# Second attention: first weights and tokens loaded ahead of the tables, operand fills shared with GpSimd, q and k projected without a copy of h

## The chip, the cores and the metric

The kernel runs on one core of a Trainium2 chip. The metric is the device time of one execution in microseconds (us), as the median of several. The engines are TensorE (PE; its weight loads are PEld), VectorE (DVE), ScalarE (ACT), GpSimd (POOL) and SyncE (SP), which issues the DMAs. A line such as L1046 is line 1046 of the kernel before.

## The reference, cut to what matters

Four layers one after the other on 4 x 1024 tokens of width 128; after each the residual is added and a layer norm taken. The change is in the third, an attention with 16 heads of 64 and four persistent key and value vectors a head:

```python
h = rms_norm(x, norm_weight)
qkv = h @ w_qkv.T
q, k, v = jnp.split(qkv, 3, axis=-1)      # each to (b, heads, n, 64)
q = apply_rope(q)
k = apply_rope(k)
k = jnp.concatenate([pm, k], axis=2)      # pm: 4 persistent vectors a head
v = jnp.concatenate([pm, v], axis=2)
scores = jnp.einsum('bhid,bhjd->bhij', q, k) * scale
attn = jax.nn.softmax(jnp.where(causal, scores, min), axis=-1)
out = jnp.einsum('bhij,bhjd->bhid', attn, v)
return out.transpose(0, 2, 1, 3).reshape(b, n, 1024) @ w_out.T
```

## The kernel before, in words

`program` runs the stages one after the other; each is a block (`nc.Block()`) in which every engine has an instruction stream of its own, ordered by semaphores, and a block ends when all engines have ended theirs. `swiglu` leaves the normalised tokens, transposed, in the SBUF tensor `hT` (128 features x 4096 tokens). Then `attention1` runs, then the mixture of experts, `moe`.

`attention1` has two blocks. The first, `prep`, from L893, fills what stays the same. SP loads the tables: rope (1024 KB), the persistent keys (twice 16 KB) and values (16 KB) and the output weights `wo` (512 KB), and waits for them (L896 to L903). GpSimd makes three masks (L908 to L919). VectorE fills the constant parts of the operands (L923 to L944). These exist in two buffers, p = 0 and 1, for two heads each: `kHH` and `kL1` (keys with their rounding error apart), `q2`, `v` and `hb`. For each buffer it fills the edges of `hb` and `v` (L926, L927), and for each head five pieces: the 124 columns behind the keys of `kHH` and `kL1` (L929, L930), the other half of `q2` with 1024 columns (L931), the other half of `kL1` with 1152 (L932), and in it a row of ones (L935), which waits for the fill before it. Then it splits the persistent keys into two parts, `pmp` (L936 to L944), for which it waits for SP's loads.

The second block works on 32 pairs of heads: 4 batches of 8 pairs, pair n in buffer n % 2. `pairs` (L951) writes out the first turn of two pairs, loops over 14 turns (`Fori`, L963), and writes out the last turn. In the loop n is a register, so that whatever depends on it is worked out by an engine's sequencer as it runs. While pair n's scores and maxima are made, the exps and products of pair n - 1 run and q, k and v of pair n + 1 are projected. The order on each engine is written out by hand by step m: `QK_AT` puts the projections of q and k at steps 1 and 2, `SCORES_AT` the scores at 3 to 12, and so on.

SP's `load_w` (L980) brings pair n's weights into `w[p]` (192 KB, L985) and copies the batch's 1024 tokens from `hT` into `hb[p]` (512 KB, L986), behind NPM = 4 empty columns; both add to `w_ready[p]`. In the loop it runs two pairs ahead; for pairs 0 and 1 it is the first thing that SP does in the block (L1018). TensorE's `proj_qk` (L1042) waits for both:

```python
pe.wait_ge(w_ready[p], n // 2 * 32 + 32)
s = sa_use(n * 2 + t + 1)
for c in range(2):
    last = nc.tensor.matmul(s[:, c * CH:(c + 1) * CH], w[p][:, t, :],
                            hb[p][:, NPM + c * CH:NPM + (c + 1) * CH], start=True, stop=True)
```

`proj_v` (L1050, matmuls L1055) projects v from `hb`, whose four empty columns shift the tokens against the blocks. From the projection of q or k ScalarE makes a copy (`raw`, L1248), SP swaps its rows by DMA (`swapped`, L997), VectorE multiplies with rope (`cosine` L1302, `sine` L1306) and adds (`roped` L1314), and ScalarE and GpSimd make the operands of the scores. `proj_out` (L1143) takes its weights from `wo` at a place that depends on n.

Of the kernel before, what the change touches and what calls it, by code (L numbers as in the profile page):

```python
# [15 lines left out]
F32 = mybir.dt.float32  # L16
# [5 lines left out]
B, S, D = 4, 1024, 128  # L22
# [767 lines left out]
def attention1(nc, d, k, hT, x_tok):  # L790
# [68 lines left out]
    with ExitStack() as ctx:  # L859
# [17 lines left out]
        rec, ones, oT = two("recip", [P, CH]), sb("ones", [P, HD1]), two("oT", [P, CH])  # L877
        idb, maskq, maskk = sb("ident_bf", [P, P], BF16), sb("mask_qk", [P, P], BF16), sb("mask_kq", [P, P + 2 * NPM], BF16)
        sa, stp, po = pt("scores", [P, S]), pt("scoresT", [P, CH]), pt("outT", [P, CH])
        w_ready = [sem("w_ready0"), sem("w_ready1")]  # L880
        m_row = [sem("m_row0"), sem("m_row1")]
        rope_loaded, pm_loaded, wo_loaded = sem("rope_loaded"), sem("pm_loaded"), sem("wo_loaded")
        set_done, parts_done = sem("set_done"), sem("parts_done")
# [1 line left out]
        rope_done, stack_done, ql_done, kl_done = sem("rope_done"), sem("stack_done"), sem("ql_done"), sem("kl_done")  # L885
        m_done, pv_done, add_done = sem("m_done"), sem("pv_done"), sem("add_done")
        ln_done, rec_done, oT_done, pm_done = sem("ln_done"), sem("rec_done"), sem("oT_done"), sem("pm_done")
        vpm_done = sem("vpm_done")
        raw_done, cos_done, sin_done = sem("raw_done"), sem("cos_done"), [sem("sin_done0"), sem("sin_done1")]
        swap_done = [sem("swap_done0"), sem("swap_done1")]  # L890

# [1 line left out]
        with nc.Block() as prep:  # L893
            @prep.sync
            def _(sp):
                sp.dma_start(rope[:], d["rope"]).then_inc(rope_loaded, 16)  # L896
                for h in range(2):
                    sp.dma_start(pm32[rows(h), :, :], d["pm_kT"]).then_inc(pm_loaded, 16)
                sp.dma_start(pmv[:], d["pm_v"]).then_inc(pm_loaded, 16)
                sp.dma_start(wo[:], d["attn_wT"]).then_inc(wo_loaded, 16)  # L900
                sp.wait_ge(rope_loaded, 16)
                sp.wait_ge(wo_loaded, 16)
                sp.wait_ge(pm_loaded, 48)  # L903

            @prep.gpsimd
            def _(pool):
                for t in (maskq, maskk):
                    nc.gpsimd.memset(t[:], 0.0)  # L908
                nc.gpsimd.memset(idb[:], 0.0).then_inc(set_done, 1)
                pool.wait_ge(set_done, 1)  # L910
                nc.gpsimd.affine_select(out=idb[:], in_=idb[:], compare_op=ALU.not_equal, fill=1.0, base=0,
                                        pattern=[[-1, P]], channel_multiplier=1)

                nc.gpsimd.affine_select(out=maskq[:], in_=maskq[:], compare_op=ALU.is_ge, fill=NEG, base=0,
                                        pattern=[[-1, P]], channel_multiplier=1)

                for a, width in ((0, P), (P + NPM, NPM)):
                    nc.gpsimd.affine_select(out=maskk[:, a:a + width], in_=maskk[:, a:a + width], compare_op=ALU.is_ge, fill=NEG,
                                            base=0, pattern=[[1, width]], channel_multiplier=-1)  # L919

            @prep.vector
            def _(dve):
                nc.vector.memset(ones[:], 1.0)  # L923
                n = 0
                for p in range(2):
                    nc.vector.memset(hb[p][:, 0:NPM], 0.0)  # L926
                    nc.vector.memset(v[p][:, NI, :, :], 0.0)  # L927
                    for h in range(2):
                        nc.vector.memset(kHH[p][h][:, S + NPM:KW].bitcast(F32), 0.0)  # L929
                        nc.vector.memset(kL1[p][h][rows(h), S + NPM:KW].bitcast(F32), 0.0)  # L930
                        nc.vector.memset(q2[p][h][other(h), :].bitcast(F32), 0.0)  # L931
                        nc.vector.memset(kL1[p][h][other(h), :].bitcast(F32), 0.0).then_inc(parts_done, 1)  # L932
                        n += 1
                        dve.wait_ge(parts_done, n)
                        nc.vector.memset(kL1[p][h][mrow(h):mrow(h) + 1, :].bitcast(F32), 1.0)  # L935
# [42 lines left out]
        def _(sp):  # L978
            st = Ring(TURNS - 1, ST_USES)

            def load_w(n, p):
                pair, tokens = now(sp, n % NP1), now(sp, n // NP1 * S)

                wait_if(sp, ql_done, n * 2 - 2 if not isinstance(n, int) or n >= 2 else 0)
                sp.dma_start(w[p][:], d["qkv_wT"][bass.ds(pair, 1)].rearrange("o q a b -> (o q) a b")).then_inc(w_ready[p], 16)  # L985
                sp.dma_start(hb[p][:, NPM:NPM + S], hT[:, bass.ds(tokens, S)]).then_inc(w_ready[p], 16)  # L986

            def row_out(h, p):
                use, _ = st.next()
# [25 lines left out]
                if before is not None:  # L1015
                    st.next()

            for p in range(2):  # L1018
                load_w(p, p)
            for t in range(2):  # L1020
                swapped(0, t)
            pairs(sp, body, (st,))
# [2 lines left out]
        def _(pe):  # L1025
# [14 lines left out]
                return stp[r], use  # L1040

            def proj_qk(n, p, t):  # L1042
                pe.wait_ge(w_ready[p], n // 2 * 32 + 32)
                s = sa_use(n * 2 + t + 1)
                for c in range(2):
                    last = nc.tensor.matmul(s[:, c * CH:(c + 1) * CH], w[p][:, t, :],  # L1046
                                            hb[p][:, NPM + c * CH:NPM + (c + 1) * CH], start=True, stop=True)
                last.then_inc(sa_full, 1)

            def proj_v(n, p, between):  # L1050
                s = sa_use()
                for t in range(NI):
                    if t == TC:
                        between()
# [86 lines left out]
                last.then_inc(st_full, 1)  # L1141

            def proj_out(n, c):  # L1143
                pe.wait_ge(oT_done, n * 2 + c + 1)
                s = sa_use()
                for t in range(TC):
# [144 lines left out]
        def _(dve):  # L1291
# [5 lines left out]
                return sa[r], sav.next()[0]  # L1297

            def cosine(n, t):

                dve.wait_ge(swap_done[t], n * 32 + 32)
                nc.vector.tensor_tensor(t1[t][:], t1[t][:], rope[:, 0, :], ALU.mult).then_inc(cos_done, 1)  # L1302
# [120 lines left out]
        def _(pool):  # L1423
# [12 lines left out]
                                            ALU.subtract).then_inc(kl_done, 1)  # L1436

            def pm_values(n, p):

                wait_if(pool, kl_done, n * 2)  # L1440
                pool.wait_ge(sa_free, sav.count())
# [372 lines left out]
```

## Time and profile before

| what | us |
|---|---|
| median of 3 runs | 2861.44 |
| the runs | 2861.38 to 2861.46 |
| profiled execution, its own time | 2862.6 |
| its span, first to last instruction | 2860.8 |

The profile shows one execution. Times in its rows count from the span's start. In a timeline row stand start, length, engine, line, operation, output <- inputs, shape and count, and in brackets the engine's idle time before it with what ended it. A `q` behind an engine marks its sequencer. The granted clock of TensorE stands as a share of 2.4 GHz; it has two levels, 1.2 and 2.4.

### The profile page before, as it was taken

The numbers are of one execution on the slowest core, as the hardware profiler recorded it, in microseconds if no ns is written. First come the engines' busy times: TensorE is split into PE (matmuls) and PEld (weight loads), VectorE is DVE, ScalarE is ACT, GpSimd is POOL, SyncE is SP. The second block draws the span as 40 slices with busy tenths as digits, with TensorE's granted clock in tenths as the row PEclk, the third lists the DMA queues.
The fourth block names the chain that finished last, engine by engine and source line by source line (L and its number), as shares of the span: only waits on it lengthen the run. The fifth ranks groups of instructions, "written<-read, shape, count | busy, mean of one in ns | idle before, by whom it ended". The sixth has DMA issues, their size and how long they took to land. (4 is left out here: it accounts for less than half of the span.)

```text
span 2860.8 us, 46653 instructions
## 1 busy us (share of the span) xinstructions
PE 2557.6 (89%) x14656; PEld 1446.9 (51%) x14656; DVE 2094.4 (73%) x3468; ACT 1685.8 (59%) x2780; POOL 335.1 (12%) x512
## 2 busy tenths in 40 slices
PE   4788888888785579999999999999999969999998
PEld 2111111111553345555555555555555548888888
DVE  5999999999665668888888888888888832222232
ACT  2799999999331145556655566556665534444443
POOL 0000000000332211111110111101111100000000
PEclk7899999999887879999999999999999989999999
DMA  5411011100000011111110101111111010000000
GB/s 158 96 34 31 20 33 33 33 16 1 2 8 9 23 75 51 43 43 40 50 50 35 50 40 50 46 39 50 40 50 43 8 67 5 5 5 5 5 5 8
DMA packets 48231, 100.04 MB, mean 35 GB/s; under 512 B 7005, under 2 KB 24550, under 8 KB 47626
## 3 DMA queue, kind: packets, MB, share of 16 engines
q1 hardware_dynamic: 48138, 98.80, 10.9%
q8 instruction: 58, 0.95, 0.1%
q14 instruction: 35, 0.29, 0.0%
HBM read 37.70 MB, written 10.49 MB: 17 GB/s over the span
## 5 line engine op out<-in xcount | busy, mean ns | idle before, releaser
L357 DVE TENSOR_REDUCE s_neg_max<-s_scores 128x1 f32<-128x1024 f32 x512 | 598.5, 1215 | 41.3 <-PE s_scores L298 33.9
L382 ACT ACTIVATE s_exps<-s_scores,s_neg_max 128x1024 f32<-128x1024 f32 x512 | 568.3, 1112 | 64.2 <-DVE s_neg_max L357 61.2
L1224 ACT ACTIVATE s_exps<-s_scoresT 128x512 f32<-128x512 f32 (+3 forms) x640 | 279.5, 467 | 282.0 <-PE s_scoresT L1103 130.8
L1328 DVE TENSOR_REDUCE s_max<-s_scores 128x1 f32<-128x132 f32 (+7 forms) x512 | 367.4, 754 | 52.9 <-PE s_scores L1076 49.9
L298 PE MATMUL s_scores<-s_q_stack,s_k_stack 96*128 96x512 bf16 x1024 | 317.3, 397 | 86.6 <-ACT s_exps L382 49.2
L1368 DVE TENSOR_TENSOR s_exp_sum<-s_exp_sum,s_exps 128x1024 f32<-128x1024 f32 (+4 forms) x384 | 314.9, 820 | 76.1 <-PE s_outT L1125 65.1
L1601 ACT ACTIVATE s_hT<-s_ps_h,s_b 128x512 f32<-128x512 f32 x288 | 193.0, 688 | 226.9 <-PE s_ps_h L1534 226.1
L1099 PE MATMUL s_scoresT<-s_q,s_kHH 128*128 128x512 f32 (+3 forms) x768 | 322.2, 420 | 2.9
L312 PE MATMUL s_post_acc<-s_exps,s_v_scaled 128*32 128x512 f32 x2048 | 279.8, 620 | 22.5 <-ACT post L372 21.8
L1688 DVE SCALAR_TENSOR_TENSOR s_acc<-s_ps_o,s_gates,s_acc 128x128 f32<-128x128 f32 x256 | 72.1, 345 | 302.7 <-PE s_ps_o L1547 302.7
L298 PEld LDWEIGHTS s_scores<-s_q_stack,s_k_stack 96*128 96x128 bf16 x1024 | 61.4, 98 | 432.4 <-ACT s_exps L382 381.0
L1547 PE MATMUL s_ps_o<-s_w,s_hT 128*128 128x128 f32 x2304 | 274.9, 276 | 0.0
L1547 PEld LDWEIGHTS s_ps_o<-s_w,s_hT 128*128 128x128 f32 x2304 | 268.5, 192 | 8.5
L1100 PE MATMUL s_scoresT<-s_q,s_kL 128*128 128x512 f32 (+3 forms) x768 | 266.7, 347 | 0.0
L1099 PEld LDWEIGHTS s_scoresT<-s_q,s_kHH 128*128 128x128 f32 x768 | 146.4, 191 | 231.5 <-issue 129.8
L1125 PE MATMUL s_outT<-s_exps,s_v 128*64 128x512 f32 (+3 forms) x1280 | 255.8, 487 | 0.0
L1072 PE MATMUL s_scores<-s_kHH,s_q 128*128 128x512 f32 (+3 forms) x768 | 233.3, 387 | 6.2 <-DVE s_max L1328 4.8
L1072 PEld LDWEIGHTS s_scores<-s_kHH,s_q 128*128 128x128 f32 x768 | 137.8, 198 | 37.3 <-issue 21.0
L1046 PE MATMUL s_scores<-s_h_batch,s_w 128*128 128x512 f32 x256 | 127.0, 620 | 29.9 <-DMA s_h_batch<-hT 22.9
L1435 POOL TENSOR_TENSOR s_kL<-s_qk,s_kHH 64x1024 fp32r<-64x1024 f32 x64 | 151.5, 2368 | 5.1
L1100 PEld LDWEIGHTS s_scoresT<-s_q,s_kL 128*128 128x128 f32 x768 | 145.8, 190 | 6.3 <-issue 0.2
L1204 ACT ACTIVATE s_q<-s_qk 64x1024 fp32r<-64x1024 f32 x128 | 134.8, 1053 | 9.5 <-DVE s_qk L1314 7.0
(194 smaller groups left out, 3741.4 us busy)
## 6 DMA issues: line engine op xcount, KB each, us to landing
s_t_sin<-s_t_cos SPq DMA_DIRECT2D x128, 256.0 KB, 2.3
s_h_batch<-hT SPq DMA_DIRECT2D x32, 512.0 KB, 3.3
s_q_stack<-q_parts SPq DMA_DIRECT2D x48, 192.0 KB
s_k_stack<-k_parts SPq DMA_DIRECT2D x48, 192.0 KB
s_w<-qkv_wT SPq DMA_DIRECT2D x32, 192.0 KB, 2.4
k_parts<-s_qk_parts SPq DMA_DIRECT2D x40, 128.0 KB, 2.4
q_parts<-s_qk_parts SPq DMA_DIRECT2D x24, 128.0 KB, 2.4
s_w<-w1T SPq DMA_DIRECT2D x1, 2304.0 KB, 8.6
```

What stands on the lines that cost most here:

```text
L298: last = nc.tensor.matmul(ps[n % RING][:, half * CH:(half + 1) * CH], ks[p][:, h, (u % QG) * P:(u % QG + 1) * P], qs[p][:, h, half * CH:(h ...
L312: last = nc.tensor.matmul(po[32 * h:32 * h + 32, half * CH:(half + 1) * CH], vz[:, u % RING, h, :], e[:, u % RING, h, half * CH:(half + 1) ...
L357: nc.vector.tensor_reduce(nm[:, u % RING, h:h + 1], ps[n % RING][:], AX, ALU.max, negate=True).then_inc(max_ready, 1)
L382: nc.scalar.activation(e[:, u % RING, h, :], ps[n % RING][:], ACT.Exp, bias=nm[:, u % RING, h:h + 1], accum_out=den[:, u % RING, h:h + 1]) ...
L1072: last = nc.tensor.matmul(s[:, col + a:col + b], qi, kHH[p][h][:, first + a:first + b], start=True, stop=(b < keys))
L1099: nc.tensor.matmul(s[:, 0:n_q], kHH[p][h][:, keys], q1[p][h][:, at], start=True, stop=False)
L1100: last = nc.tensor.matmul(s[:, 0:n_q], kL1[p][h][:, keys], q2[p][h][:, at], start=False, stop=not diag)
L1125: last = nc.tensor.matmul(po[c][rows(h), qs], v[p][:, j, h, :], e_of[:, h, 0:n_q], start=(j == 0), stop=not tail, skip_group_check=True)
L1224: nc.scalar.activation(out[:, 0:n_q], stp[r][:, 0:n_q], ACT.Exp, scale=SCALE).then_inc(st_free, 1)
L1328: last = nc.vector.tensor_reduce(dst, src, AX, ALU.max)
L1368: nc.vector.tensor_tensor(esum[c][:, :, to], esum[c][:, :, to], e[RANK[m] % EB][:, :, of], ALU.add).then_inc(add_done, 1)
L1547: last = nc.tensor.matmul(ps_o[r][:, t, :], hT[r][:, f, tok], w2[:, e, f, :], start=(e > 0 and f == 0), stop=(f == NF - 1))
```

## The change

SP issues the weights and tokens of pairs 0 and 1 first thing in the `prep` block, ahead of the tables; the second block no longer issues them. SP's waits for the tables go; in their place VectorE waits for rope at the first `cosine`, TensorE for the output weights at the first `proj_out`, and GpSimd for the persistent vectors at the first `pm_values`. GpSimd fills the five pieces of each head of buffer 1, each waiting for the one before; VectorE keeps those of buffer 0. The tokens get a semaphore of their own, `hb_ready`, for which only `proj_v` waits. `proj_qk` reads its tokens from `hT`, at a place that depends on n.

```diff
@@ prep, SP
+                for p in range(2):
+                    sp.dma_start(w[p][:], d["qkv_wT"][p:p + 1].rearrange("o q a b -> (o q) a b")).then_inc(w_ready[p], 16)
+                    sp.dma_start(hb[p][:, NPM:NPM + S], hT[:, 0:S]).then_inc(hb_ready[p], 16)
                 sp.dma_start(rope[:], d["rope"]).then_inc(rope_loaded, 16)
...
                 sp.dma_start(wo[:], d["attn_wT"]).then_inc(wo_loaded, 16)
-                sp.wait_ge(rope_loaded, 16)
-                sp.wait_ge(wo_loaded, 16)
-                sp.wait_ge(pm_loaded, 48)
@@ prep, GpSimd
                 for t in (maskq, maskk):
                     nc.gpsimd.memset(t[:], 0.0)
+                n = 0
+                for h in range(2):
+                    for t, value in ((kHH[1][h][:, S + NPM:KW], 0.0), (kL1[1][h][rows(h), S + NPM:KW], 0.0),
+                                     (q2[1][h][other(h), :], 0.0), (kL1[1][h][other(h), :], 0.0),
+                                     (kL1[1][h][mrow(h):mrow(h) + 1, :], 1.0)):
+                        wait_if(pool, zero_done, n)
+                        nc.gpsimd.memset(t.bitcast(F32), value).then_inc(zero_done, 1)
+                        n += 1
+                pool.wait_ge(zero_done, n)
                 nc.gpsimd.memset(idb[:], 0.0).then_inc(set_done, 1)
@@ prep, VectorE
                 for p in range(2):
                     nc.vector.memset(hb[p][:, 0:NPM], 0.0)
                     nc.vector.memset(v[p][:, NI, :, :], 0.0)
+                for p in range(1):
                     for h in range(2):
@@ load_w
-                sp.dma_start(hb[p][:, NPM:NPM + S], hT[:, bass.ds(tokens, S)]).then_inc(w_ready[p], 16)
+                sp.dma_start(hb[p][:, NPM:NPM + S], hT[:, bass.ds(tokens, S)]).then_inc(hb_ready[p], 16)
@@ second block, SP
-            for p in range(2):
-                load_w(p, p)
@@ proj_qk, proj_v
-                pe.wait_ge(w_ready[p], n // 2 * 32 + 32)
+                pe.wait_ge(w_ready[p], n // 2 * 16 + 16)
                 s = sa_use(n * 2 + t + 1)
+                tokens = now(pe, n // NP1 * S)
...
-                                            hb[p][:, NPM + c * CH:NPM + (c + 1) * CH], start=True, stop=True)
+                                            hT[:, bass.ds(tokens + c * CH, CH)], start=True, stop=True)
...
             def proj_v(n, p, between):
                 s = sa_use()
+                pe.wait_ge(hb_ready[p], n // 2 * 16 + 16)
@@ proj_out, cosine, pm_values
+                if isinstance(n, int) and n == 0:
+                    pe.wait_ge(wo_loaded, 16)
...
+                if isinstance(n, int) and n == 0:
+                    dve.wait_ge(rope_loaded, 16)
...
+                if isinstance(n, int) and n == 0:
+                    pool.wait_ge(pm_loaded, 48)
```

## Rows read from the trace of the kernel before

**Rows 1.** The page's first line.

```profile
span 2860.8 us, 46653 instructions
```

**Rows 2.** Windows: us; PE, PEld, DVE, ACT, POOL busy (instructions); PEclk, DMA share, GB/s.

```profile
983.00:1001.00 18.00, 0.00 (x0) 0.00 (x0) 14.27 (x31) 0.00 (x0) 1.44 (x7) 0.50 0.26 91
...
1005.00:1008.20 3.20, 3.18 (x4) 1.51 (x5) 0.00 (x0) 0.00 (x0) 0.00 (x0) 0.51 0.49 195
...
1028.60:1049.10 20.50, 15.55 (x52) 10.61 (x53) 18.35 (x25) 1.77 (x4) 0.00 (x0) 0.50 0.10 36
...
1100.00:2200.00 1100.00, 1091.18 (x6167) 634.63 (x6166) 953.57 (x1269) 655.57 (x1102) 165.68 (x189) 1.00 0.11 44
```

**Rows 3.** Timeline of TensorE, the second block's first matmuls.

```profile
1005.02 5.24 PE L1046 MATMUL s_scores<-s_h_batch,s_w 128*128 128x512 f32 x8 [22.91 <-DMA s_h_batch<-hT]
```

**Rows 4.** Timeline of VectorE in the preparing block.

```profile
983.34 0.16 DVE L929 MEMSET s_kHH<- 128x124 f32 x1
...
983.88 0.91 DVE L931 MEMSET s_q<- 64x1024 f32 x1 [0.25 <-issue]
...
991.59 0.16 DVE L929 MEMSET s_kHH<- 128x124 f32 x1
...
999.69 0.17 DVE L936 MEMSET s_pm_parts<- 128x128 f32 x1
```

**Rows 5.** Timeline of SP's queue, first issues of the two blocks.

```profile
983.00 0.33 SPq L896 DMA_DIRECT2D s_rope<-rope  x1
...
1001.02 0.33 SPq L985 DMA_DIRECT2D s_w<-qkv_wT  x1
...
1002.60 0.78 SPq L986 DMA_DIRECT2D s_h_batch<-hT  x1
```

**Rows 6.** SP's longest wait in the preparing block; rope and first tokens, issue to landing.

```profile
SPq L903 <- DMA s_out_w<-attn_wT: 4.2, 1, 4.2
...
s_rope<-rope SPq DMA_DIRECT2D x1, 1024.0 KB, 5.0
...
DMA to landing us min/median/max: 3.6/4.1/4.6
```

**Rows 7.** Timeline of GpSimd: earlier fills, a step waiting for its last, and its preparing block.

```profile
66.32 0.20 POOL L398 MEMSET ident<- 128x128 f32 x1
66.46 0.42 POOL L399 MEMSET s_v_scaled<- 128x384 f32 x1
...
974.95 0.21 POOL L91 TENSOR_TENSOR s_ve<-s_mv,eps 128x4 f32<-128x4 f32 x1 [1.49 <-DVE s_mv L85]
975.24 1.01 POOL L93 TENSOR_TENSOR s_rstd<-s_ve,mhalf 128x4 f32<-128x4 f32 x1
...
983.31 0.20 POOL L909 MEMSET s_ident_bf<- 128x128 bf16 x1
...
983.92 0.29 POOL L914 TENSOR_SCALAR_AFFINE_SELECT s_mask_qk<-s_mask_qk 128x128 bf16<-128x128 bf16 x1
984.16 0.44 POOL L918 TENSOR_SCALAR_AFFINE_SELECT s_mask_kq<-s_mask_kq 128x128 bf16<-128x128 bf16 x2
```

**Rows 8.** Lines' register operations (ns min/median/max, first and last start), and weight loads about one.

```profile
L986 SPq FUSED_REGOPS  x28: 94/99/106, 1120.4 to 2199.4; - x28
...
L1147 PEldq FUSED_REGOPS  x28: 94/94/108, 1090.0 to 2169.2; - x28
...
L1043 PEldq FUSED_REGOPS  x1: 92/92/92, 1528.8 to 1528.8; - x1
...
1528.78 0.19 PEld L1099 LDWEIGHTS s_scoresT<-s_q,s_kHH 128*128 128x128 f32 x1 [0.21 <-ACT s_exp_sum L1224]
...
1529.24 0.31 PEld L1046 LDWEIGHTS s_scores<-s_h_batch,s_w 128*128 128x128 f32 x2
```

**Rows 9.** TensorE by lines, 1100 to 2200: busy us, mean ns, idle before and its releaser.

```profile
L1147 PE MATMUL s_scores<-s_out_w,s_oT 128*128 x440 | 60.9, 281 | 4.3 <-DVE s_v L1330 2.9
...
L1055 PE MATMUL s_scores<-s_w,s_h_batch 128*128 128x128 f32 x432 | 58.3, 281 | 0.0
```

More of the change, by code:

```diff
@@ L879, in attention1 @@
         sa, stp, po = pt("scores", [P, S]), pt("scoresT", [P, CH]), pt("outT", [P, CH])
-        w_ready = [sem("w_ready0"), sem("w_ready1")]
+        w_ready, hb_ready = [sem("w_ready0"), sem("w_ready1")], [sem("hb_ready0"), sem("hb_ready1")]
         m_row = [sem("m_row0"), sem("m_row1")]
@@ L887, in attention1 @@
         ln_done, rec_done, oT_done, pm_done = sem("ln_done"), sem("rec_done"), sem("oT_done"), sem("pm_done")
-        vpm_done = sem("vpm_done")
+        vpm_done, zero_done = sem("vpm_done"), sem("zero_done")
         raw_done, cos_done, sin_done = sem("raw_done"), sem("cos_done"), [sem("sin_done0"), sem("sin_done1")]
```

## The prediction

> **What bounds the kernel now.** I read the page's slices first, then the windows of the second attention, then single rows of its start. The profiled execution took 2862.6 us, of which 2860.8 us is the span [rows 1]; the median of the three runs is 2861.44, so the sum below is made against a run that is 1.2 us above it. The change touches one stage only. In the loop of that stage TensorE is busy 1091 of 1100 us at 2.4 GHz, while VectorE is busy 954 [rows 2]: there TensorE sets the time, and only what makes TensorE wait can lengthen or shorten it. Ahead of the loop TensorE does nothing for 22.9 us: its first projection starts at 1005.02, and the row says that it waited for the DMA of h_batch [rows 3]. That label names only the last link. Until 1001 us the preparing block runs, in which TensorE has no work at all and DMA is busy a quarter of the time [rows 2]; the block ends when its slowest engine ends. That is VectorE, which fills operands without a pause: the fills of buffer 0 from 983.34, those of buffer 1 from 991.59, the fill of the persistent parts at 999.69 [rows 4]. SP issued its tables from 983.00 on and was held by its own waits only 4.2 us, until about 989.8 [rows 5, 6]. So two things stand one behind the other in front of the first matmul: VectorE's fills, then, at 1001.02, the loads that the next block issues [rows 5]. Nothing else was going on meanwhile, so what either loses is lost by the whole chain behind it.
>
> **Part 1, fills shared with GpSimd.** The ten fills of buffer 1 leave VectorE. VectorE still fills the edges of h_batch and v of buffer 1, now ahead of buffer 0's fills: moved, not removed. The part removed is 999.69 - 991.59 = 8.1 us [rows 4]; with it the last part of the block would run from 991.6 and the block would end near 992.9, where it ended near 1001.0. GpSimd has to be done by then. No row shows its fills of this size, so I scale: 128 columns take 0.20 us and 384 take 0.42 [rows 7], that is 0.86 ns a column. Each head has two of 124 columns (0.20 each), one of 1024 (0.97) and two of 1152 (1.08 each): 3.53 us, twice 7.06. Each fill waits for the one before it; a GpSimd step that waits for GpSimd's last one starts 975.24 - 974.95 - 0.21 = 0.08 us behind it [rows 7], ten times 0.8. The fills start at 983.31, where the identity's fill now stands, and are done at 991.2; 0.08 later comes what now runs from 983.31 to 984.60 (1.29 us [rows 7]). GpSimd is done at 992.6, just ahead of VectorE. This is the closest race of the change. Lower end: nothing lost. Upper end: the spacing of the two small fills (66.46 - 66.32 = 0.14 us for 128 columns [rows 7]) gives 1.09 ns a column and some 0.4 us more a head, and waits twice as long 0.8 us more: 1.6 us in all, so 1.3 us behind VectorE. I take 0, since VectorE's own rows of the same sizes (0.91 us for 1024 columns [rows 4]) are in line with the scaled ones. The Trainium skill (Perfetto Trace Analysis, GPSIMD Engine Instruction) holds GpSimd's reported spans to be unreliable and says to time by start-to-start spacing; by that rule GpSimd ends at 993.3 and the sum is 0.4 us smaller.
>
> **Part 2, first loads ahead of the tables.** Weights and tokens of both buffers are issued at 983.0 and not at 1001.02. The first matmul then no longer waits from the block's start at 1001.02 to 1005.02: 4.0 us [rows 3, 5]. What hides the loads is the fill work: they took until 1002.60 + 4.6 = 1007.2 for all four [rows 5, 6], 6.2 us, so they land by 989.2, 3.7 us before the block ends. If the fills were nothing, these loads would be the bound again. The four issues take 2.4 us of SP's queue, and the five table issues behind them start that much later. Who waits for them: VectorE wants the persistent vectors in front of its last part, at 991.8. Their bytes stand behind 1.4 MB and the 1 MB of rope. At best rope, issued at 985.4, lands 5.0 us later [rows 6], 990.4; at worst nothing overlaps, 983.0 + 6.2 + 5.0 = 994.2. So 0 to 2.4 us; I take 0, as the loads' issue and transfer overlap in the rows of now. The new wait for rope stands in front of the first cosine, and behind it all of VectorE; but the cosine comes behind the first projection, more than 3.2 us of matmuls from about 993.0 on [rows 2], a copy by ScalarE and a DMA, and rope lands by 994.2 at the latest. The output weights are wanted two pairs later, the persistent values by GpSimd after VectorE had them. SP's three waits are gone and nobody depended on them except through the new ones: nothing.
>
> **Part 3, q and k projected from hT.** The matmuls keep shape and count; what is added is TensorE's address. In the two outer turns it is a constant. In the loop, 28 pairs with two calls each, TensorE's sequencer has to work it out. The nearest rows: the value of the same expression costs SP 99 ns once a pair, and TensorE has two such operations a pair already, 92 ns for the value of its wait and 94 for the output weights' address [rows 8]. I expect two a call at most, and one wait more (the tokens' semaphore) for the values' projection. Are they on the path? The operation for the wait runs at 1528.8, right behind a wait that ended 1528.78, and the projection's first weight load at 1529.24 [rows 8]: the sequencer is 0.46 us ahead, 0.09 of it used. Two operations of 94 ns fit. So 0. The other end is that all are exposed: 28 x (4 x 0.094 + 0.05) = 12.0 us. I take 0, because TensorE's matmuls with such an address, the output projections, take 281 ns like the values' projection with a fixed one, and of the 4.3 us of idle time in front of them in 1100 most is put down to VectorE [rows 9].
>
> **Clock.** TensorE starts cold either way: its first 3.2 us ran at 1.2 GHz, and so did most of 1028.6 to 1049.1 [rows 2]. Work moves against the rises and falls of the granted clock; a rise 3.2 us earlier or later is worth 1.6 us. Several such places lie in the start and in the stages behind; I take 0 and allow 4 us either way.
>
> **Sum.** -8.1 - 4.0 + 0 + 0 = -12.1 us: 2862.6 becomes 2850.5 for the profiled execution, and the median of 2861.44 becomes **2849.3 us** (-0.42%). What is late next is VectorE's chain of rotary steps, which only moves with the first projection.
>
> **Rivals.** *TensorE's sequencer becomes the bound (slower).* If every one of the eight matmul passes of a pair's projections works out its own address, on the path, a pair pays 8 x 0.094 + 0.05 = 0.80 us and 28 pairs 22.5: 2871.8. For it: TensorE has no slack in the loop [rows 2]. Against it: one such operation serves all of a pair's output projections [rows 8], and the lead of 0.46 us. It decides from 0.43 us a pair on (12.1 / 28). Half-way cases, with 0.23 to 0.64 us a pair, end near 2856 to 2867, mostly within the bound of no difference.
>
> *GpSimd and VectorE can't fill at the same time.* Then the fills are only handed over, the block ends near 1001 as now, and Part 2 alone is left: 2857.4. For it: both write the same memory. Against it: GpSimd's select at 983.92 took 0.29 us and the next started at 984.16, under a VectorE fill that ran from 983.88 for 0.91 us [rows 4, 7]. The Trainium skill (SBUF — State Buffer, Two separate sides) says that the two engines share a port pair as an exclusive lock in certain modes, the loser fully blocked; by that rule, did it hold for fills, the time is this rival's, and the trace does not show such a block.
>
> *The tables become the wait.* The preparing block doesn't end earlier by as much as VectorE saves, because the vectors land late: 2.4 us at most, 2851.7; inside the range.
>
> **Numbers.** A measurement of this kernel can tell about 0.2%, 5.7 us, from no change. The forecast, its small terms and the clock included, 0.80, all of it faster by more than that. Fills that block each other 0.06 and half-way exposure 0.09: no difference. The sequencer as the bound 0.05: slower. The range goes from 2845.3 (forecast and 4 us of clock) to 2857.5, which takes in the late tables, a late GpSimd, the blocked fills and the lower half of the half-way cases.
>
> **What would show it.** Right: VectorE's persistent fill near 991.6, the next block near 992.9, the first projection at once behind it and without a DMA wait, near 993.0; the loop's pairs as long as now; the sequencer's new operations with no new idle time in front of the projection. Wrong: GpSimd's last select later than 993.5 (Part 1); VectorE idle in front of the cast of the persistent vectors (Part 2); a longer pair with TensorE waiting for its own sequencer (Part 3); a different share of half clock behind 1050 (clock).

## The result, and the profile after

The changed kernel took 2843.33 us as the median of eight runs (2837.31 to 2852.95), beside 2861.24 us of the kernel before (2858.22 to 2861.46; in other comparisons its executions lay anywhere from 2851 to 2866): a ratio of 0.9942, interval 0.9928 to 0.9956, or 16.6 us less (12.6 to 20.6). Forecast were 12.1 us less, and no less than 2845.3 us. Compared once more on another chip it came to 0.9962 (0.9947 to 0.9976), 10.9 us less. The profiled execution took 2842.15 us with a span of 2839.9, against 2862.6 and 2860.8 [rows 1].

First the place of the change. VectorE's first fill in the preparing block of the kernel before, from which distances are counted below, and then the timeline of VectorE in the same block of the changed kernel:

```profile
983.10 0.11 DVE L923 MEMSET s_ones<- 128x64 f32 x1 [2.15 <-PEq L629]
```

```profile
981.45 0.11 DVE L932 MEMSET s_ones<- 128x64 f32 x1 [2.16 <-PEq L629]
...
985.88 0.16 DVE L939 MEMSET s_kHH<- 128x124 f32 x1
...
989.93 0.17 DVE L946 MEMSET s_pm_parts<- 128x128 f32 x1
991.75 0.20 DVE L949 CAST s_pm_parts<-s_pm 128x64 fp32r<-128x64 f32 x1 [1.65 <-DMA s_pm_v_all<-pm_v]
```

The ten fills of buffer 1 are gone (the row at 985.88 is the second head of buffer 0); the fill of the persistent parts comes 8.48 us behind the block's first fill, where it came 16.6 behind it (983.10 to 999.69 [rows 4]). Behind it stands a new wait, 1.65 us for the persistent vectors. The same stretch of GpSimd:

```profile
982.17 0.95 POOL L915 MEMSET s_q<- 64x1024 f32 x1
983.17 2.16 POOL L915 MEMSET s_kL<- 64x1152 f32 x2
985.39 0.21 POOL L915 MEMSET s_kHH<- 128x124 f32 x1
...
990.00 0.44 POOL L927 TENSOR_SCALAR_AFFINE_SELECT s_mask_kq<-s_mask_kq 128x128 bf16<-128x128 bf16 x2
```

A fill of 1024 columns takes 0.95 us and one of 1152 takes 1.08; VectorE beside it takes the same 8.1 us for a buffer as before, so neither blocks the other. GpSimd ends at 990.44, 9.0 us behind the block's first fill. SP's queue, and TensorE's first projection:

```profile
981.35 0.33 SPq L897 DMA_DIRECT2D s_w<-qkv_wT  x1
...
982.99 0.80 SPq L898 DMA_DIRECT2D s_h_batch<-hT  x1
983.83 0.62 SPq L899 DMA_DIRECT2D s_rope<-rope  x1
984.49 1.84 SPq L901 DMA_DIRECT2D s_pm<-pm_kT  x2
986.37 0.87 SPq L902 DMA_DIRECT2D s_pm_v_all<-pm_v  x1
```

```profile
992.92 5.27 PE L1055 MATMUL s_scores<-hT,s_w 128*128 128x512 f32 x8 [12.46 <-PEq L893]
```

The projection waits for the block's end (PEq L893) and for no DMA. It starts 11.48 us behind the block's first fill; before it was 21.92 (983.10 to 1005.02 [rows 3]).

The loop. The window that answers to the last of [rows 2] (us; PE, PEld, DVE, ACT, POOL busy; clock, DMA share, GB/s), and from the views of two lines their register operations (ns min/median/max, first and last start), to be held against [rows 8]:

```profile
1100.00:2200.00 1100.00, 1090.69 (x6173) 634.76 (x6172) 952.44 (x1267) 653.76 (x1099) 166.19 (x190) 1.00 0.12 44
```

```profile
L1055 PEldq FUSED_REGOPS  x56: 56/77/98, 1077.4 to 2156.8; - x56
...
L1159 PEldq FUSED_REGOPS  x28: 89/92/103, 1078.0 to 2157.4; - x28
```

The address of the tokens is worked out 56 times, once a call, in 56 to 98 ns; the last output projection of the loop starts 1079.4 us behind the first, before 1079.2 [rows 8]. So no cost of the address is to be seen.

These stages account for half of the difference. Stage by stage the profiled executions differ by -1.65 us ahead of the block's first fill, where nothing was changed, -10.44 to the first projection, +0.3 from there to the end of the attention, -0.1 to the mixture's first result, and **-8.95 in the mixture of experts**, in which no line was edited. The mixture's loop (`for i in range(2)` written out, then `Fori(2, 4)`, L1502 before, L1518 after) has two rounds. What TensorE does at the turn from the first to the second, before (the last transposes of one round, then the first matmuls of the next):

```profile
2655.69 0.60 PE L1568 MATMUL s_ps_t<-ident,s_gates 128*9 128x128 f32 x4
2658.23 0.50 PE L1532 MATMUL s_ps_h<-s_x_high,s_w_high 128*128 128x512 f32 x1 [1.94 <-issue]
2658.57 0.39 PE L1533 MATMUL s_ps_h<-s_x_low,s_w_high 128*128 128x512 f32 x1
2661.03 0.80 PE L1534 MATMUL s_ps_h<-s_x_high,s_w_low 128*128 128x512 f32 x1 [2.08 <-issue]
2661.62 0.63 PE L1532 MATMUL s_ps_h<-s_x_high,s_w_high 128*128 128x512 f32 x1
```

and after:

```profile
2645.41 0.60 PE L1584 MATMUL s_ps_t<-ident,s_gates 128*9 128x128 f32 x4
2645.76 0.47 PE L1548 MATMUL s_ps_h<-s_x_high,s_w_high 128*128 128x512 f32 x1
2646.08 0.40 PE L1549 MATMUL s_ps_h<-s_x_low,s_w_high 128*128 128x512 f32 x1
```

Before, TensorE stood still twice, for 1.94 and 2.08 us, and waited for nothing but its own issue; then a matmul of 512 columns took 0.63 us instead of 0.39, with a granted clock of 0.50 from 2661 to 2664, the lower level. After, nothing of it. The branch that closes the loop, in the views of its line (first before, then after):

```profile
L1502 PEldq COMPARE_BRANCH  x2: 82/1854/3627, 2654.2 to 2791.0; - x2
```

```profile
L1518 PEldq COMPARE_BRANCH  x2: 76/144/211, 2644.0 to 2770.1; - x2
```

The first of the two is taken, the second leaves the loop. The taken one took 3627 ns before and 211 after. And in the view of DMA queues (packets, MB, share of 16 engines), for the 132 us from 2650 to 2782 before, queue q8 moved

```profile
q8 instruction: 9, 0.15, 0.5%
```

while the same view of after, for the 122 us from 2640 to 2762, has no q8. The first of the nine starts at 2655.2, while the branch is held (2654.2 to 2657.8), the second at 2658.6, just ahead of the second pause.

Over the whole run it is 58 packets before and 49 after. 0.80 MB over 49 packets is 16 KB each. As built, TensorE's stream is 12,623 instructions of 64 bytes before and 12,633 after (six waits and four register operations more, ahead of the mixture): 49.3 packets. So after, each packet is fetched about once, and before, nine are fetched again in the second round. (The expectations below count 4533 and 4543, with each matmul of the program as one instruction; the ten are the same.)

Not all of the 8.95 us is the branch's. The chunk of 512 tokens behind the branch took 72.1 us, where a chunk without any disturbance takes 63.1. In the same chunk TensorE waits for VectorE's tokens, as it does in each chunk, and here the clock fell once more behind this wait (0.55 from 2676.9 to 2680.5):

```profile
2676.94 0.84 PE L1555 MATMUL s_ps_t<-ident,s_x 128*128 128x128 f32 x4 [1.81 <-DVE s_x L99]
2677.44 0.78 PE L1532 MATMUL s_ps_h<-s_x_high,s_w_high 128*128 128x512 f32 x1
2678.01 0.63 PE L1533 MATMUL s_ps_h<-s_x_low,s_w_high 128*128 128x512 f32 x1
```

Such a fall alone makes a chunk 64.7 us long, 1.6 more, behind quick branches too (see e9). The profile of before has two of them, that of after one. So of the 8.95 us some 7.4 belong to the branch (72.1 less 64.7) and 1.6 to one fall fewer.

### The profile page after: what moved, and what is told of

It is laid out like the page before. It is cut to its first block and busy times, and to the rows that moved or that the text cites. A ratio compares the mean times of both kernels' runs of the same rounds, so it can differ in the third digit from the quotient of the medians.

```text
span 2839.9 us, 46742 instructions
## 1 busy us (share of the span) xinstructions
PE 2549.1 (90%) x14656; PEld 1439.7 (51%) x14656; DVE 2088.7 (74%) x3458; ACT 1687.1 (59%) x2780; POOL 342.6 (12%) x522
## 5 line engine op out<-in xcount | busy, mean ns | idle before, releaser
L382 ACT ACTIVATE s_exps<-s_scores,s_neg_max 128x1024 f32<-128x1024 f32 x512 | 568.8, 1113 | 63.1 <-DVE s_neg_max L357 60.2
L1704 DVE SCALAR_TENSOR_TENSOR s_acc<-s_ps_o,s_gates,s_acc 128x128 f32<-128x128 f32 x256 | 72.1, 345 | 301.0 <-PE s_ps_o L1563 301.0
L1055 PE MATMUL s_scores<-hT,s_w 128*128 (+1 forms) x256 | 127.0, 620 | 19.5 <-PEq L893 12.5
```

Source lines behind the costliest of these rows:

```text
L382: nc.scalar.activation(e[:, u % RING, h, :], ps[n % RING][:], ACT.Exp, bias=nm[:, u % RING, h:h + 1], accum_out=den[:, u % RING, h:h + 1]) ...
```

## The experiments

**Theory:** the parts of the change are worth what the start shows, and the rest comes from the ten instructions, which move the mixture's loop to a place where its branch finds the loop's code at hand. **Rivals:** the gain in the mixture is scatter of the clock; or it follows from the change's work (less traffic, another order). All times are medians in us, each with its ratio to the kernel before on the same chip, whose median there was 2856.9 (e1 to e4), 2858.5 (e5 to e8), 2860.8 (e9 to e12) and 2861.6 (e13 to e16); a gain in us below is worked out from the ratio where it is set against before. "Start" is the time from the block's first fill to the first projection in the profiled execution, "branch" the taken branch of the mixture's loop on TensorE.

| run | us | ratio (interval) | start us | branch ns |
|---|---|---|---|---|
| before, profiled above | 2861.24 | 1 | 21.92 | 3627 |
| changed | 2843.33 | 0.9942 (0.9928, 0.9956) | 11.48 | 211 |
| e1 before, 10 instructions more | 2851.92 | 0.9978 (0.9966, 0.9991) | 21.98 | 211 |
| e2 Part 3 alone | 2856.43 | 0.9994 (0.9982, 1.0006) | 20.35 | 211 |
| e3 Part 1 alone | 2851.38 | 0.9982 (0.9968, 0.9995) | 14.46 | 3347 |
| e4 Part 2 alone | 2855.13 | 0.9996 (0.9986, 1.0007) | 17.95 | 3647 |
| e5 changed again | 2848.86 | 0.9962 (0.9947, 0.9976) | 12.67 | 211 |
| e6 changed, 246 more | 2858.66 | 0.9999 (0.9990, 1.0008) | 12.54 | 3322 |
| e7 vectors first | 2843.02 | 0.9942 (0.9927, 0.9957) | 9.87 | 211 |
| e8 Part 3 undone, padded | 2846.19 | 0.9954 (0.9939, 0.9969) | 12.01 | 211 |
| e9 before, later turn | 2839.32 | 0.9929 (0.9916, 0.9943) | 21.62 | 3607 |
| e10 e9, 10 more | 2833.26 | 0.9907 (0.9892, 0.9922) | 22.02 | 211 |
| e11 changed, later turn | 2829.09 | 0.9892 (0.9877, 0.9907) | 12.93 | 211 |
| e12 e7 and e11 | 2826.37 | 0.9884 (0.9868, 0.9899) | 9.87 | 211 |
| e13 Part 1, later turn | 2837.69 | 0.9916 (0.9903, 0.9930) | 14.46 | 3387 |
| e14 Part 2, later turn | 2837.51 | 0.9921 (0.9907, 0.9935) | 17.95 | 3327 |
| e15 Part 3, later turn | 2832.68 | 0.9897 (0.9881, 0.9913) | 20.46 | 211 |
| e16 e9 again | 2843.39 | 0.9936 (0.9922, 0.9949) | 21.78 | 3527 |
| e17 changed, 64 more (one execution) | 2845.18 | | 11.96 | 3407 |
| e18 before, 138 more (one execution) | 2860.65 | | 21.81 | 3562 |

**e1: the kernel before with ten instructions more**, waits that are already met, two to an instruction, in front of the mixture's first expert.

```diff
                 if not back:
+                    for _ in range(20):
+                        pe.wait_ge(wr_loaded, 16)
                     pe.wait_ge(w1l_done, 1)
```

> The kernel before, with ten instructions more in TensorE's stream: 20 waits for the router's weights, already met, two to an instruction, in the idle time ahead of the mixture of experts' first expert. It does the same work at the same times, and its TensorE stream is as long as that of the changed kernel (4543 instructions as built). Theory place (the 9 us that the changed kernel gains in the mixture of experts come from where the loop lies in TensorE's code): the branch back takes about 0.2 us, not 3.6, the chunk behind it 63 us, not 72, and the time falls by 8 to 10 us to about 2852. Theory clock (they come from work that starts 12 us earlier against the granted clock): branch and time as before, 2861.

Nothing of the change is in it, and it is 6.3 us faster (2.6 to 9.7), where 8 to 10 were expected. Its branch, and TensorE behind it:

```profile
L1502 PEldq COMPARE_BRANCH  x2: 76/144/211, 2654.2 to 2780.3; - x2
```

```profile
2655.94 0.47 PE L1532 MATMUL s_ps_h<-s_x_high,s_w_high 128*128 128x512 f32 x1
```

So neither rival is needed for the branch: the length of the stream does it.

**e2, e3, e4: one part alone.** e2 has the diff's `proj_qk`, `proj_v` and `load_w`; e3 the fills of GpSimd and VectorE's `range(1)`; e4 the loads first and the waits moved (tokens still on `w_ready`).

> Part 3 alone: q and k projected from hT, the tokens' semaphore apart; fills and loads as before. TensorE's stream has 4543 instructions too. First projection near 1005, 1228 us from the first values' copy to the last (the address is hidden). Theory place: a quick branch, 8 to 10 us less than before, about 2852. Theory clock: 2861. If the address is on the path: up to 12 us more than either.

> Part 1 alone: fills shared with GpSimd, loads and projections as before, TensorE's stream unchanged (4533). The persistent vectors land before VectorE is there, so the preparing block ends 8.1 us earlier and the loads' 4 us stay. Theory place: 2853, the slow branch stays. Theory clock: any value within 10 us below that, with a quick branch or none of the 9 us.

> Part 2 alone: the first loads ahead of the tables, SP's waits moved to the users; VectorE does all fills, projections from h_batch, TensorE's stream 4533. The loads' 4.0 us go, and the wait for the vectors is hidden behind the fills of both buffers: 2857. Theory place: the slow branch stays.

The first projections of the three, each from its timeline of TensorE:

```profile
1001.08 6.02 PE L1047 MATMUL s_scores<-hT,s_w 128*128 128x512 f32 x8 [21.34 <-DMA s_w<-qkv_wT]
```

```profile
996.99 3.78 PE L1056 MATMUL s_scores<-s_h_batch,s_w 128*128 128x512 f32 x4 [15.44 <-DMA s_h_batch<-hT]
```

```profile
996.95 5.53 PE L1044 MATMUL s_scores<-s_h_batch,s_w 128*128 128x512 f32 x8 [18.93 <-PEq L893]
```

Part 3 takes 1.57 us from the start, since the projection waits for the weights alone. Part 1 takes 7.46: VectorE is done 8.1 us earlier, and the loads behind the block, issued from 992.37, take 4.6 us instead of 4.0. Part 2 takes 3.97. The branch is quick in e2 alone, the only one of the three with the longer stream. The times are less clear than the rows: by their ratios e3 gained 5.1 us and e4 1.1, where 8.1 and 4.0 were expected, and e2 gained 1.7 us only, where its start and its branch promise 8. Its profiled execution, 2853.8 us, is 8.8 below that of before, though three waits in the mixture's chunks were followed by the lower clock in it, 1.6 us each (see e9); its ten runs reach from 2851.3 to 2859.5. e2 did not settle what the place is worth.

**e5: the changed kernel once more.**

> The changed kernel unchanged, once more, beside the three others: a second trace. Theory place: VectorE's wait for the vectors (1.65 us), the quick branch and the first projection 11.5 us behind the block's start are there again, as they belong to the program; what differs between its two traces lies in the granted clock. Theory clock: the branch or the first projection differ too.

The start and the branch come again, the time less so: five such drops of the clock in the profile where the first had one, and the vectors came later:

```profile
990.68 0.20 DVE L949 CAST s_pm_parts<-s_pm 128x64 fp32r<-128x64 f32 x1 [2.84 <-DMA s_pm_v_all<-pm_v]
```

**e6: 246 instructions more**, so that the stream is 256 longer than before's. Waits as in e1, 40, 140 and 312 in three places ahead of the mixture's loop.

> The changed kernel with 246 instructions more in TensorE's stream (492 waits for the router's weights, already met, two to an instruction), spread over TensorE's idle times ahead of the mixture of experts' first expert; the stream is then 256 instructions longer than that of the kernel before (4789 against 4533). Theory place, with the further assumption that a stretch of 256 instructions leaves the loop where it lay before in the pieces in which code is fetched: the slow branch is back, about 3.5 us, its chunk takes 69 to 72 us, and the time rises by 4 to 9 us against the changed kernel. Theory clock, or place without that assumption: quick branch, no rise.

The slow branch is back with all that belongs to it (and the start is unchanged):

```profile
L1518 PEldq COMPARE_BRANCH  x2: 83/1702/3322, 2648.1 to 2784.8; - x2
```

```profile
2651.70 0.49 PE L1548 MATMUL s_ps_h<-s_x_high,s_w_high 128*128 128x512 f32 x1 [1.56 <-issue]
2652.03 0.40 PE L1549 MATMUL s_ps_h<-s_x_low,s_w_high 128*128 128x512 f32 x1
2654.95 0.80 PE L1550 MATMUL s_ps_h<-s_x_high,s_w_low 128*128 128x512 f32 x1 [2.53 <-issue]
```

The added instructions cost some 8 us themselves ahead of the mixture's first result (53.2 us from the load of its weights instead of 45.0), so of the 9.8 us to e5 only the rest, under 2 us, can be the branch's, beside five falls of the clock in the profile of e5 and two in that of e6. What e6 shows is the place, by its rows, and not what it is worth.

**e7: the vectors first.** `pm` and `pm_v` are issued ahead of the weights and tokens.

```diff
+                for h in range(2):
+                    sp.dma_start(pm32[rows(h), :, :], d["pm_kT"]).then_inc(pm_loaded, 16)
+                sp.dma_start(pmv[:], d["pm_v"]).then_inc(pm_loaded, 16)
                 for p in range(2):
```

> The changed kernel with the persistent keys and values issued ahead of the weights and tokens; TensorE's stream is the same. VectorE no longer waits in front of the cast of the persistent vectors: the block ends 1.6 us earlier, with GpSimd done a little before VectorE, and the first projection comes 9.9 us behind the block's start, not 11.5. The time falls by 1.6 us against the changed kernel, too little to be seen in the times, but clear in the trace. If weights or tokens then land too late: a wait for the DMA in front of the first projection.

```profile
991.50 0.17 DVE L946 MEMSET s_pm_parts<- 128x128 f32 x1
991.70 0.20 DVE L949 CAST s_pm_parts<-s_pm 128x64 fp32r<-128x64 f32 x1
```

The wait is gone, and the start is 9.87 us, 12.05 less than before. In the median e7 is 5.8 us below e5 beside it, where 1.6 were expected; its profile has no fall of the clock in the mixture, that of e5 five.

**e8: the change without Part 3**, q and k projected from `hb` again, with eight waits to keep the length of the stream.

```diff
-                tokens = now(pe, n // NP1 * S)
...
-                                            hT[:, bass.ds(tokens + c * CH, CH)], start=True, stop=True)
+                                            hb[p][:, NPM + c * CH:NPM + (c + 1) * CH], start=True, stop=True)
```

> The changed kernel with Part 3 undone: q and k projected from h_batch, with a wait for the tokens, no address on TensorE; four waits already met ahead of the mixture of experts keep the stream at 4543 instructions. If the address costs nothing: 1228 us from the first values' copy to the last, the first projection 11.5 us behind the block's start, the quick branch, and the time of the changed kernel. If the address is on the path: shorter, by up to 12 us.

2.7 us less than e5 beside it: inside both intervals. So no worth of Part 3 in the loop and no cost is seen. The stretch from the first projection to the last output projection says the same: 1308.9 to 1310.2 us in the profiles without the address, 1309.2 to 1310.6 in those with it.

**e9 to e12: the later turn.** Early in each chunk of the mixture, TensorE waits for VectorE's normalised tokens of the next chunk, in the changed kernel until 2659.30:

```profile
2659.30 0.66 PE L1571 MATMUL s_ps_t<-ident,s_x 128*128 128x128 f32 x4 [1.81 <-DVE s_x L99]
```

Behind some of these waits the clock falls to 1.2 GHz (0.55 in the row of before above), behind others not, and with a fall the chunk takes 64.7 us instead of 63.1. To take this scatter away the four kernels make the turn one expert later (on TensorE alone):

```diff
-                        if front and e == 1:
+                        if front and e == 2:
                             x_turn(c, p)
```

> The kernel before, with the turn of the next chunk's tokens in the mixture of experts one expert later on TensorE (behind the first expert's second product, not ahead of it), when the layer norm is long done. The seven waits of 1.8 us for VectorE go, 12.6 us. Theory clock (the scatter of the times and the chunks of 64.7 us come from drops of the granted clock behind these waits): no more chunk at 1.6 us over its neighbours except behind the slow branch, and a smaller scatter. Theory place: the branch stays slow, 3.4 to 3.7 us, one chunk 6 to 9 us longer. About 2844.

> The kernel before with the later turn and with the ten instructions more in TensorE's stream. Theory place: quick branch, no long chunk; 6 to 9 us under the kernel with the later turn alone, now without the scatter. Theory clock alone: no difference between the two.

> The changed kernel with the later turn: quick branch, no drops in the chunks. The difference to the kernel before with the later turn is then that of place (6 to 9 us) and of the preparing block (10.4 less what VectorE's wait varies): 15 to 19 us; the difference to the one with ten instructions more is the preparing block alone, 9 to 10.5 us. About 2828.

> The changed kernel with the persistent vectors issued first and with the later turn: the version that should beat both. 1.6 to 2.8 us under the changed kernel with the later turn (VectorE's wait gone), first projection 9.9 us behind the block's start. About 2826.

In e11 the same transposes come without a wait:

```profile
2654.02 0.60 PE L1571 MATMUL s_ps_t<-ident,s_x 128*128 128x128 f32 x4
```

All chunks take 61.1 us, but for 68.4 in e9, the one behind the slow branch: there the place is worth 7.4 us in the profile and 6.1 in the medians. e11 missed: 4.2 us less than e10, where 9 to 10.5 were expected. The start is 9.1 us shorter in the profiles; in them 3.4 are lost ahead of the change, in stages that are the same in both: VectorE's first fill is at 977.05 in e10 and at 980.48 in e11. Over all kernels of this study that first fill lies anywhere from 976.98 to 983.84. And VectorE waited 3.10 us for the vectors. Whether the same holds in the other executions, on which the median rests, isn't shown. e12, the changed kernel with the vectors first and the later turn, is the fastest of all, 33 us below the kernel before by its ratio; most of that, 20 us in e9, is the later turn.

**e13 to e16: the parts alone with the later turn**, to settle what e2 and e11 left open.

> Part 1 alone, with the later turn of the mixture's tokens, so that the drops of the clock between its chunks are gone and the time scatters less; TensorE's stream is as long as that of before. Theory (parts add up, the mixture's place in the code is a term of its own): first projection about 14.5 us behind the preparing block's start instead of 22, slow back branch of 3.3 to 3.7 us stays, so 7.5 us less than the kernel of before with the later turn (e16 on the same chip). Rival (the start's gain is given back behind it): within 3 us of e16 although the start is shorter.

> Part 2 alone with the later turn; stream as long as that of before. Theory: 4.0 us less than e16, first projection at 18.0 us, slow back branch stays. Rival: within 1.5 us of e16.

> Part 3 alone with the later turn; stream ten instructions longer. Theory: the quick back branch of 0.2 us, first expert of the mixture as short as the others, so 6 us less than e16 for the place and 1.6 for the first projection, which waits for the weights alone: 7 to 8 us less in all. Rival (the longer stream is worth nothing by itself, as the time of the same edit without the later turn would have it, 2 us less than before): 1 to 3 us less than e16.

> The kernel before with the later turn, once more, on the chip of the three above, as what they are compared with. Expected near 2840 us with the slow back branch of 3.6 us, as in its first run (2839.3).

Less than e16: 5.7 us for Part 1 (7.5 expected), 5.9 for Part 2 (4.0), 10.7 for Part 3 with its longer stream (7 to 8). e16 itself is 4.1 us above e9, the same kernel, so each of these is good to some 4 us. The rival for Part 3, that the longer stream is worth nothing, falls: e15's mixture has all its chunks at 61.1 us, e16's has one of 68.1.

**e17, e18: places in between.** As built, the loop is 1780 instructions, 113,920 bytes, 6.95 packets of q8. It lies over seven blocks of 256 instructions or over eight.

> The changed kernel with 64 instructions more ahead of the mixture's loop (128 waits that are already met). Nothing else changes. The loop is 1780 of TensorE's instructions, 113,920 bytes, 6.95 of the 16,384-byte packets of queue q8, so over seven or eight such blocks according to where it begins. Theory 1 (it must lie in seven of them to come round without fetching, which leaves a margin of 12 instructions in 256): the branch is slow again, 3.3 to 3.7 us, q8 58 or 59 packets. Theory 2 (only a certain bad place, just short of the start of a block, is slow, most places are quick): 0.2 us and 49 or 50 packets.

> The kernel before with 138 instructions more ahead of the mixture's loop, that is 128 beyond the padded kernel whose branch was quick: half of the 256 that brought the slow branch back. Theory 1 (seven blocks needed): slow, 3.3 to 3.7 us, 58 or 59 packets. Theory 2 (most places are quick): 0.2 us, 49 or 50 packets.

Both are slow, with 58 packets each on q8:

```profile
L1518 PEldq COMPARE_BRANCH  x2: 83/1745/3407, 2645.2 to 2773.2; - x2
```

```profile
L1502 PEldq COMPARE_BRANCH  x2: 83/1822/3562, 2657.6 to 2789.0; - x2
```

So the quick place is the rare one: of five places tried (0, 10, 74, 138 and 256 instructions behind that of before) one is quick. That fits a loop that has to lie in seven blocks, which leaves a margin of 12 instructions in 256.

The pauses show where the blocks lie. In all eight profiles at the place of before, or 256 further on, six recorded instructions run between the branch and the second pause: two register operations, two weight loads and two matmuls (at 2658.23 and 2658.57 in the rows of before above). Then TensorE stands still and the second packet comes. So there the loop begins some six instructions ahead of the end of a block and reaches into eight. Ten instructions more put its beginning some four behind the start of a block, and 4 + 1780 is less than 1792, seven blocks. In e17 and e18, where by this account it begins far from a block's end, there is no second pause. This is an estimate from the rows; no row names the blocks.

What the slow branch costs varies: in e17 TensorE stood idle only once, for 1.65 us, with no fall of the clock behind it, and that chunk took 1.9 us more than its neighbours. Over the ten profiles with a slow branch it is 1.9 to 7.7 us, a fall of the clock behind the wait for tokens taken off.

## Why the prediction was right where it was, and wrong in its sum

**Part 1 was right.** The row that was to be seen is there: the persistent fill 8.10 us nearer to the block's start, as forecast; GpSimd done 9.0 us behind it, where 992.6 less 983.10, or 9.5, was worked out. The fills took 0.95 and 1.08 us, where 0.97 and 1.08 were scaled from [rows 7]. The Trainium skill (Perfetto Trace Analysis, GPSIMD Engine Instruction) holds reported spans on GpSimd to be unreliable and goes by start-to-start spacing. Here the two differ little: the fill of 1024 starts 1.00 us ahead of the next, 0.05 more than its reported length. The 10.2 us that the prediction drew from the spacing of two other fills (993.3 less 983.10) did not come. Both engines filled at the same time at full speed, so the rival of blocked fills is out; the exclusive lock that the Trainium skill (SBUF — State Buffer, Two separate sides) states for certain modes of VectorE is not seen in these rows.

**Part 2 was right in its main term and had one at the wrong end.** Loads ahead: -4.0 forecast, -3.97 in e4. The wait for the persistent vectors was taken as 0, with 0 to 2.4 as its ends; it took 1.65 us in the first profile, and 2.84 in e5 and 3.10 in e11, past the upper end. So the start gained 10.44 us and not 12.1. The forecast named the place where it would show, VectorE idle ahead of the cast, and the reason, 2.4 MB in front of them; it chose the wrong end, and the issues of the vectors alone took 2.71 us of SP's queue. With the vectors first (e7) the start shrinks by 12.05 us, the forecast's sum.

**Part 3 was right inside the loop.** One operation a call, not the two allowed, and the loop as long as before. The sequencer as the bound, and the half-way cases, are out. e2 shows a gain that overlaps with Part 2: without the wait for the tokens the first projection comes 1.6 us earlier.

**What failed is the sum: it stopped at the end of the attention.** The step that failed is the 0 with which Part 3's new instructions went into it. The prediction asked what each of them costs where it runs, and there 0 was right. But they also lengthen TensorE's stream by ten, and this moved the mixture's loop, 1500 us later, to a place where its back branch takes 0.2 us instead of 3.6. That term was not in the sum and not among the rivals; it is 7.4 us in the first pair of profiles, and 5.8 to 7.4 in those with the later turn (61.1 us against 66.9 to 68.4 for the chunk behind the branch). The row of the slow branch was in the trace of before and could have been read. With the terms as measured the profiled sum is -10.4 for the start, -7.4 for the branch, -1.6 for one fall of the clock fewer and -1.65 ahead of the change, with +0.3 and -0.1 in between: -20.8, against -20.9 of span.

**The clock's allowance was too small in kind, not only in size.** 4 us were allowed for rises and falls that the change moves. The profiles show scatter of that size that no change makes: 6.9 us ahead of the block's first fill, and 1.6 us for each fall behind the waits of the mixture's chunks, none to five in a profile. Scatter of this size is enough for 16.6 us less on one chip and 10.9 on another; the two profiles differ by four falls. That the second figure lies near the forecast's 12.1 is luck: it holds the quick branch, of which the forecast knew nothing, and falls of the clock and late vectors that take part of it back. The gain of the start alone is shown in the rows, 9 to 10.4 us; in medians of kernels with the same quick branch it is anything from 4.2 (e11 beside e10) to 10 (the changed kernel and e1, by their ratios). How much the place is worth in a mean over executions is known to a few us only. That the clock's drops in the chunks come from the wait of 1.81 us is supported by e9 to e12, in which wait and drops went together; why one such wait has a drop behind it and the next has none stays open.

## What to carry to other kernels

When a change adds or removes instructions on an engine, look at every large loop of that engine behind it: read the row of its taken back branch, and the packets of the instruction queue in its rounds; if the branch takes microseconds, a few instructions that do nothing may help (ten gave 6.3 us here, in e1, about as much as the best single part of the change), and ten real ones may lose as much. A small transfer that is wanted early belongs ahead of the large ones, even if its place was harmless in the old order: 48 KB behind 2.4 MB cost 1.6 to 3.1 us here, and nothing in front of them. And an edit's own worth is read from the stage that it touches, as a distance between two rows, before it is read from the medians.

## What the runs showed of the hardware

- A taken back branch of a loop of 1780 instructions on TensorE took 211 ns in each of nine kernels in which the loop lies at the changed kernel's place, and 3.3 to 3.65 us in the others, with nine packets fetched again in the round behind it. The Trainium skill (Runtime: NRT & Kernel Launch, Instruction fetch mechanics) states 128 KiB of instruction memory for TensorE, filled in blocks of 16 KiB, and that a taken branch to a target outside the current window of two blocks forces a fetch. The runs agree with blocks of that size: 16 KB a packet, and the same behaviour 256 instructions further on. They don't agree with a window of two blocks: at the quick place nearly seven came round without a packet. Why the loop doesn't come round at the other places, where it lies over eight blocks, as many as 128 KiB hold, isn't shown outright. That a block ahead is fetched as well, so that nine would be needed, fits the rows: nine packets came for the eight blocks of the second round, the last at 2776.6, 14 us ahead of the branch that leaves the loop.
- GpSimd fills nearly as fast as VectorE, both at once: 0.95 and 0.91 us for 64x1024, 1.08 and 1.02 for 64x1152.
- The issue of the two small loads of 16 KB took SP 1.84 us together in the changed kernel, behind five larger loads, and 1.21 in e7, at the head of the queue, and in e3, behind rope alone; a load of weights, 192 KB, took 0.33 at the head.
